# Second norm's rows on ScalarE, one selection round moved, the last groups' softmax and hidden pairs moved

### Which function is being tuned?

```python
h = patches(x) @ W_embed + b_embed + pos_embed          # 32 images, 196 patches
h = concat([h, txt], axis=1)                            # 324 tokens x 256
h = h + retention(layernorm(h), Wq, Wk, Wv, W1, W2, gn_w, gn_b)   # 8 heads, decay mask
xn = layernorm(h)                                       # the second norm
probs = softmax(xn @ gate_w.T, axis=-1)                 # 8 experts
g, m = top_k(probs.transpose(0, 2, 1), 81)              # each expert takes 81 tokens of an image
y = gelu(xn[m] @ w1) @ w2                               # 256 -> 1024 -> 256
h = h + scatter_add(g * y at m)
```

### Which lines change?

ScalarE instead of VectorE writes `xs`, as an activation with scale `rs2` and bias `nb2 = -mean * rs2`; VectorE makes `nb2`. Of the eleven rounds of an inner group one moves from the second image (part 8) to the first (part 4), and so the packing now comes directly behind the second image's first three rounds. The exponential and what follows it are deferred for the last group as for the inner ones; for the group ahead of the last the exponential comes after the fourth block of first products, not the second; the last softmax stands behind more expert work. In the last two groups the leading half of pair 1 is made on VectorE too.

```diff
--- before.py
+++ after.py
@@ -76,9 +76,7 @@
 RQ, RV, RK, RG = 0, 1, 2, 3
 NR = 5
 PASSES = ((0, 0), (1, 0), (0, 1))
-DVE_PAIRS = (3,)
 NH = 3
-ACT_PAIRS = FO // 2 - len(DVE_PAIRS)
 
 
 C_DQ = 0
@@ -113,6 +111,16 @@
     return e // NE
 
 
+def on_vector(e):
+
+    return (1, 3) if group_of(e) >= NG - 2 else (3,)
+
+
+def vector_pairs(e):
+
+    return sum(len(on_vector(k)) for k in range(e))
+
+
 def fetched(e):
 
     return 16 * sum(SIZES[group_of(k)] for k in range(e % 2, e + 1, 2))
@@ -129,7 +137,7 @@
 
 
 QUICK = {"mask": 3, 8: 1, 10: 2, 2: 1, "post": 1, "norm2": 1, 4: ROUNDS}
-CALM = ({"mask": 3, 8: 1, 1: 1, 2: 1, "post": 1}, {"mask": 3, 8: ROUNDS})
+CALM = ({"mask": 3, 8: 1, 1: 1, 2: 1, "post": 1, 4: 1}, {"mask": ROUNDS})
 
 
 def calm(g):
@@ -208,7 +216,7 @@
             put(0, ("index", g - 1))
         put(GAP[12], ("attn", i, 12))
         if i + 1 == FIRST[g + 1]:
-            put(0, ("soft", g))
+            put(GAP_ROUTE if g + 1 == NG else 0, ("soft", g))
     g = NG - 1
     put(GAP_ROUTE, ("turnp", g))
     put(0, ("choose", g, -1))
@@ -301,11 +309,11 @@
             merged += ([("prob", owed)] if ready else [("exp", owed), ("prob", owed)])
             owed, ready = None, False
         merged.append(step)
-        if step[0] == "soft" and 2 <= step[1] < NG - 1:
+        if step[0] == "soft" and 2 <= step[1]:
             owed, ready = step[1], False
         elif step[0] == "soft":
             merged += [("exp", step[1]), ("prob", step[1])]
-        elif owed is not None and not ready and step[0] == "mm1" and step[2] == 1:
+        elif owed is not None and not ready and step[0] == "mm1" and step[2] == (3 if owed == NG - 2 else 1):
             merged.append(("exp", owed))
             ready = True
         elif owed is not None and ready and step[0] == "attn":
@@ -417,6 +425,7 @@
         mv2 = sb("mv2", [P, 3, 2])
         va2 = sb("va2", [P, 3])
         rs2 = sb("rs2", [P, 3])
+        nb2 = sb("nb2", [P, 3])
         xs = sb("xs", [P, 3, D])
         std = sb("std", [P, 3])
         near = sb("near", [P, 3, NE])
@@ -519,8 +528,8 @@
             sem("c_" + n) for n in ("xT_hi", "xT", "q", "k", "rT", "kt", "th", "s2", "s2b", "state"))
         c_scA, c_scB, c_sq, c_ss, c_rg, c_rn, c_oT, c_h2 = (
             sem("c_" + n) for n in ("scA", "scB", "sq", "ss", "rg", "rn", "oT", "h2"))
-        c_st2, c_mv2, c_rs2, c_xs, c_hi, c_lo, c_std, c_near, c_far, c_lg = (
-            sem("c_" + n) for n in ("st2", "mv2", "rs2", "xs", "hi", "lo", "std", "near", "far", "lg"))
+        c_st2, c_mv2, c_rs2, c_nb2, c_xs, c_hi, c_lo, c_std, c_near, c_far, c_lg = (
+            sem("c_" + n) for n in ("st2", "mv2", "rs2", "nb2", "xs", "hi", "lo", "std", "near", "far", "lg"))
         c_soft, c_exp, c_prob, m_pT, c_val, c_top, c_pick, m_iT, c_idx = (
             sem("c_" + n) for n in ("soft", "exp", "prob", "pT", "val", "top", "pick", "iT", "idx"))
         m_g, c_g, c_slout, c_gs = sem("mm_gather"), sem("c_gather"), sem("c_slout"), sem("c_gs")
@@ -1033,6 +1042,13 @@
 
                 def leading_rows(i):
 
+                    act.wait_ge(c_nb2, i + 1)
+                    if i:
+                        act.wait_ge(c_lo, i)
+                    for c in range(3):
+                        last = act.activation(xs[:, c, :], h2[:, i % 2, c, :], ACT.Identity, bias=nb2[:, c:c + 1],
+                                              scale=rs2[:, c:c + 1])
+                    last.then_inc(c_xs, 1)
                     act.wait_ge(c_xs, i + 1)
                     if i >= 2:
                         act.wait_ge(d_xh[i % 2], 32 * (i // 2))
@@ -1047,7 +1063,7 @@
                         .then_inc(c_gelu, 1)
                     if f == FO - 1:
                         load_weights(e + 2, 0)
-                    if f % 2 and f // 2 not in DVE_PAIRS:
+                    if f % 2 and f // 2 not in on_vector(e):
                         act.wait_ge(c_gelu, m + 1)
                         if f == 1 and e >= 2:
                             act.wait_ge(m_2, DH * (e - 1))
@@ -1310,6 +1326,7 @@
                 def post(i):
                     dve.wait_ge(M_W2, i + 1)
                     if i >= 2:
+                        dve.wait_ge(c_xs, i - 1)
                         dve.wait_ge(d_out[i % 2], 32 * (i // 2))
                     dve.tensor_tensor(h2[0:HP, i % 2, 0, :], pa[0:HP, 2, 0:D], h[0:HP, i % 2, 0, :], ALU.add)
                     dve.tensor_tensor(h2[0:HP, i % 2, 1, :].rearrange("p (b d) -> p b d", b=2),
@@ -1326,14 +1343,14 @@
 
                 def second_norm(i):
                     dve.wait_ge(c_mv2, i + 1)
+                    if i:
+                        dve.wait_ge(c_xs, i)
                     inverse_root(mv2[:, :, 1], va2[:, :], rt[:, 0:3], rs2[:, :], 1.0, XS, 9 * i, c_rs2)
                     dve.wait_ge(c_far, i + 1)
                     dve.tensor_tensor(lg[:, :, :, GROUP[i][1]], far[:, :, :],
                                       rs2[:, :].unsqueeze(2).broadcast_to([P, 3, NE]), ALU.mult).then_inc(c_lg, 1)
-                    if i:
-                        dve.wait_ge(c_hi, i)
-                        dve.wait_ge(c_lo, i)
-                    normalise(h2[:, i % 2, :, :], mv2, rs2, xs, c_xs)
+                    dve.scalar_tensor_tensor(nb2[:, :], mv2[:, :, 0], -1.0, rs2[:, :], ALU.mult, ALU.mult)\
+                        .then_inc(c_nb2, 1)
 
                 def softmax(g):
                     n = SIZES[g]
@@ -1417,12 +1434,14 @@
                     q, k, n = (FO * e + f) // 2, f // 2, SIZES[group_of(e)] * CAP
                     hi, pair = hidden(e)[:, 0, f - 1:f + 1, :], h1f[:, q % NH, :, 0:n]
                     scale = wsc[:, e % NE, 1:2]
-                    if k in DVE_PAIRS:
+                    if k in on_vector(e):
+                        if k != 3 and e >= 2:
+                            dve.wait_ge(m_2, DH * (e - 1))
                         dve.wait_ge(c_gelu, 2 * q + 2)
                         dve.tensor_scalar(hi, pair, scale, None, ALU.mult).then_inc(c_hd, 1)
-                        dve.wait_ge(c_hd, len(DVE_PAIRS) * e + DVE_PAIRS.index(k) + 1)
+                        dve.wait_ge(c_hd, vector_pairs(e) + on_vector(e).index(k) + 1)
                     else:
-                        dve.wait_ge(c_hh, ACT_PAIRS * e + k - sum(j < k for j in DVE_PAIRS) + 1)
+                        dve.wait_ge(c_hh, FO // 2 * e - vector_pairs(e) + k - sum(j < k for j in on_vector(e)) + 1)
                     dve.scalar_tensor_tensor(hidden(e)[:, 1, f - 1:f + 1, :], pair, scale, hi, ALU.mult, ALU.subtract)\
                         .then_inc(c_hl, 1)
```

### Where does the old version spend its time?

How to read it: one execution, slowest core, us unless ns; L and a number is a source line. 1 busy time by engine, 2 the same in 40 slices (tenths; PEclk the granted TensorE clock), 3 DMA queues, 4 the chain that set the end, 5 groups by cost and what they waited for, 6 DMA issues and landing times. The chain is left out here.

```text
span 1860.7 us, 38595 instructions
## 1 busy us (share of the span) xinstructions
PE 1646.8 (89%) x15178; PEld 1274.4 (68%) x15178; DVE 1318.9 (71%) x3507; ACT 786.8 (42%) x1486; POOL 759.2 (41%) x598
## 2 busy tenths in 40 slices
PE   3886767668999999999999999999999998889986
PEld 2553656557777777777777777677776776656676
DVE  4788888897688667976687768866887666654332
ACT  1220434334453444444443445444443444355454
POOL 0101323125442564336533654265434652275363
PEclk9998988789999999999999999999999999999999
DMA  9876588749876898788876988598778883466585
GB/s 133 165 173 133 86 201 194 145 139 180 174 174 155 174 195 175 155 163 190 170 160 124 193 182 155 140 187 185 171 165 158 188 179 88 120 171 171 155 242 141
DMA packets 215469, 304.64 MB, mean 164 GB/s; under 512 B 60642, under 2 KB 189882, under 8 KB 196858
## 3 DMA queue, kind: packets, MB, share of 16 engines
q1 hardware_dynamic: 139186, 123.86, 38.5%
q10 hardware_dynamic: 20552, 135.65, 21.9%
q0 software_dynamic: 55552, 42.68, 15.0%
HBM read 242.52 MB, written 59.41 MB: 162 GB/s over the span
## 5 line engine op out<-in xcount | busy, mean ns | idle before, releaser
L905 PE MATMUL pf<-xin,wr 128*128 128x324 f16 (+1 forms) x3456 | 485.5, 289 | 41.9 <-ACT h1f L1046 31.3
L1582 POOL DMA_INDIRECT out_dram<-y,slout x200 | 347.8, 1739 | 400.7 <-ACT y L1074 241.7
L927 PE MATMUL pf<-h,wr 128*128 128x324 f16 (+1 forms) x3456 | 454.2, 288 | 0.4 <-DVE h L1426 0.4
L905 PEld LDWEIGHTS pf<-xin,wr 128*128 128x128 f16 x3456 | 310.8, 98 | 173.8 <-ACT h1f L1046 40.0
L927 PEld LDWEIGHTS pf<-h,wr 128*128 128x128 f16 x3456 | 315.4, 98 | 108.3 <-issue 1.2
L1567 POOL DMA_INDIRECT xg<-x_split,idx x256 | 274.8, 1073 | 239.7 <-DVE idx L1398 152.8
L1046 ACT ACTIVATE h1f<-pf,wsc 128x324 f32<-128x324 f32 (+1 forms) x576 | 278.9, 497 | 198.0 <-PE pf L905 187.6
L1426 DVE SCALAR_TENSOR_TENSOR h<-h1f,wsc,h 128x648 f16<-128x648 f32 (+1 forms) x288 | 250.9, 882 | 157.4 <-ACT h L1054 154.6
L1063 ACT COPY yT<-pf 128x324 f32<-128x324 f32 (+1 forms) x144 | 57.1, 398 | 344.4 <-PE pf L927 344.4
L662 PE MATMUL pa<-we,xt 128*98 128x256 f32 x768 | 175.7, 386 | 0.0
L1054 ACT ACTIVATE h<-h1f,wsc 128x648 f16<-128x648 f32 (+1 forms) x216 | 167.4, 775 | 7.0
(11 more groups left out here) (165 smaller groups left out, 2163.9 us busy)
## 6 DMA issues: line engine op xcount, KB each, us to landing
wr<-w_split ACTq DMA_DIRECT2D x128, 1024.0 KB, 7.3
xt<-in_x_dram SPq DMA_DIRECT2D x160, 196.0 KB
xt<-in_x_dram SPq DMA_DIRECT2D x96, 189.0 KB
w_split<-wr SPq DMA_DIRECT2D x16, 1024.0 KB, 5.3
raw<-in_L_ffn_w_dram SPq DMA_DIRECT2D x24, 512.0 KB, 9.1
xe<-in_x_dram SPq DMA_DIRECT2D x32, 196.0 KB
out_dram<-h SPq DMA_DIRECT2D x32, 196.0 KB
x_split<-xhl SPq DMA_DIRECT2D x32, 196.0 KB
```

The lines of the kernel that those rows point to most:

```text
L905: last = pe.matmul(pf[:, m % 2, 0:n], wr[:, e % 2, 0, wp, o:o + P], xin[:, e % 2, hf, xp, 0:n], start=k == 0, stop=k == 5)
L927: last = pe.matmul(pf[:, 2 + dh, 0:n], wr[:, e % 2, 1, wp, o:o + P], hidden(e)[:, hp, f, :], start=k == 0, stop=k == 3 * FO - 1)
L1582: pool.indirect_dma_start(out=out_rows, out_offset=bass.IndirectOffsetOnAxis(ap=slout[0:n, g % 2, e % NE, c:c + 1], axis=0), in_=y[0:n, e ...
```

### How fast was the old version?

| | before |
|---|---|
| time, median of 3 runs | 1866.9 us |
| profiled execution | 1862.49 us |
| its span | 1860.7 us |
| TensorE matmul busy | 1646.8 us, 89% |
| VectorE busy | 1318.9 us, 71% |
| ScalarE busy | 786.8 us, 42% |
| GpSimd busy | 759.2 us, 41% |
| TensorE busy, 0 to 160 us | 113.16 us |
| TensorE busy, 160 to 500 us | 255.36 us of 340 |
| TensorE busy, 500 to 1300 us | 774.17 us of 800 |
| TensorE busy, 1650 to 1861 us | 182.27 us of 211 |

### What was predicted before the run?

From 500 to 1500 us TensorE was taken as nearly always busy, so savings count only by shortening its waits. 1866.9 - 12 + 1 - 4 - 3 - 7 = 1842, stated as 1844 us, between 1832 and 1859 us.

### What happened to the run time?

Run time went down by 1.1%.

The change took 1846.26 us (median of 4 runs, 1840.96 to 1853.23) against 1867.8 us before (4 runs, 1864.12 to 1869.3): ratio 0.9888, 95% interval 0.9868 to 0.9909. Timed again beside the kernel before, unaltered, it took 1844.76 us (6 runs) against 1869.22 us (17 runs): ratio 0.9864, interval 0.9831 to 0.9896. So the gain is 21 to 25 us.

| | before | after |
|---|---|---|
| profiled execution | 1862.49 us | 1840.96 us |
| its span | 1860.7 us | 1839.2 us |
| TensorE matmul busy | 1646.8 us | 1636.7 us |
| VectorE busy | 1318.9 us | 1306.5 us |
| ScalarE busy | 786.8 us | 828.5 us |

The account below looks back on a forecast made before the run.

Parts of the forecast that it names:

- the moved selection round: Transposition of the picked rows, seven inner groups: TensorE's 2.2 us wait each shrinks by 1.7 us, 12 us in all.
- moving the second norm's rows to ScalarE: Scaling leaves VectorE, 0.9 us an image; counts where TensorE waits for VectorE in the early images, 4 us.
- the softmax edits: Behind the last image: deferring takes 3 us of TensorE's 4.37 us wait for its copy of the gathered rows.
- the pair on VectorE: At the end: TensorE's 12.4 and 2.9 us waits for ScalarE's gelus shrink as gelus come sooner, 7 us.
- 1 us back for where it was put: Round put behind the first image's state: costs 1 us of the 12 us saving.
- the relief counts only in the early images: VectorE's relief helps only in the early images, where TensorE waits for it; 4 us, from 0.9 us an image.
- 4.96 us of idle ScalarE behind the conversion: After converting the leading half at 1480.29, ScalarE stands until the second products; 1.2 us of scaling fits.
- The rival that was written down: Small-factor wait and 1.2 us scaling delay gelus in all 32 images, gain halved: 1893 us; slower given 0.04.
- one pair of two that leaves ScalarE: At the end: one pair of two leaves ScalarE, 0.8 us per large-group expert, less in the last.

### Why was the prediction right in its sum and wrong in its parts?

The forecast was 1844 us, from a sum of 12 us for the moved selection round less 1, 4 us for moving the second norm's rows to ScalarE, 3 us for the softmax edits and 7 us for the pair on VectorE. The change took 1846.3 us. The sum held because the errors lay inside one pair of terms: for the round and the norm together it had 15 us, and together they gave 12 to 14 us, but neither gave anything alone and neither worked as the prediction said. That these errors came out even is luck, as the waits that took their place and the clock were not in the sum.

**The main cause.** The largest part of the gain comes from two parts that only work together. With the moved round and the second norm on ScalarE put into the kernel before, without the other parts, it took 1856.6 against 1868.4 us (ratio 0.9924, 0.9897 to 0.9951), some 12 to 14 of the 21 to 25 us. With the softmax edits added it took 1852.7 us, and with the pair, which makes it the whole change, 1844.8 us. The round alone gave a ratio of 0.9992 (0.9968 to 1.0016), the norm alone 1.0004 (0.9979 to 1.0029). The round alone trades an 11.0 us wait for the packing for 16.9 us of waits for masked scores; with the norm moved as well those are 3.4 us.

**The step that failed: the parts were priced one by one.** The prediction took 1.7 us for the round in each of seven inner groups and 1 us back for where it was put. With the round alone TensorE's wait for the packing between 500 and 1500 us did fall from 11.0 to 1.8 us, 1.8 us in each of five groups, but its wait for masked scores (the attention scores times the decay mask) rose from 2.2 to 16.9 us. VectorE had a round and the second norm's rows to do ahead of the masks, and that alone is not all: the round also pushed a split of hidden values, 0.89 us as a rule, into GpSimd's subtraction, beside which it took 2.16 to 3.37 us. All seven mask waits of 1.7 us or more, 12.9 of the 16.9 us, stand behind such a split. With the round alone 12 splits took over 2 us, with both parts 2. That is the missed term: 1 us was put down, and alone it took the whole gain.

**The norm: right that VectorE's relief pays, wrong where and why.** The prediction said that the relief counts only in the early images. Its use is to make room for the round: with both in, the masks cost 3.4 us. The early stretch, up to image 10, did get shorter too, by 3.4 and 7.5 us in the two traces of the change and by 4.9 us with both parts, against the 4 us forecast; in the whole change without the norm it got shorter by 0.3 us. But with the norm alone it got shorter by only 1.0 us, so there too the two parts go together as far as single traces tell.

**The norm on ScalarE: the gap was read at one image.** The prediction saw 4.96 us of idle ScalarE behind the conversion and let 1.2 us fit in. But where the last image of a group ends, a softmax step falls between first products, and ScalarE makes the rows there, ahead of a gelu. One scaling instruction took 0.587 us (0.4 was the estimate), the three 1.57 us, and TensorE's wait for gelus rose from 6.5 to 14.9 us between 500 and 1500 us. The rival that was written down, a gelu held up by 1.2 us in every image, happened once a group: 1.69 us at five places between 500 and 1500 us, 8.4 us in sum, not 38 us over the kernel. The Trainium skill, "ScalarE: Activation LUTs", section "What ACT_TABLE_LOAD costs", gives 186 ns and 0.833 ns per element, and 93 ns more for each per-partition operand; with scale and bias that is an estimate of 585 ns for 256 elements. By that page the trace agrees, at 587 ns.

**The middle as a whole.** The round's saved 9.2 us were spent on 8.4 us of gelu waits and 2.6 us of mask waits, so in the traces the 997 us from image 10 to image 30 came out 2 us longer. That the two parts together do better than either alone fits the waits and the clock: with either alone TensorE had 7 and 10 waits of 1.6 us or more between 500 and 1500 us and its clock fell to 1.2 GHz 4 and 5 times, with both 6 and 2. Against the one trace of before (5 waits, 1 fall) these counts show no gain. The prediction had no term for the clock. Over the timed runs the median of the mean granted clock was 0.961 or 0.962 before, 0.962 with the round alone, 0.9635 with the norm alone, 0.967 with both and 0.9685 for the whole change in its second set. The time at half clock is 2 x (1 - clock) x time. For the whole change that is 116 us (0.9685 of 1845 us) against 146 us before (0.961 of 1869 us); if TensorE had work in all of the difference, half of it, 15 of the 24 us, is the clock's. For the two parts together it is up to 10 of the 12 to 14 us (0.967 of 1857 against 0.962 of 1868 us). These are upper bounds from the records, not a separate cause: no edit here changes the clock without changing the waits.

The Trainium skill, "TensorE: Matmul & The Clock Gate", section "HAM oscillation — how this bites in real kernels", tells of a kernel where each wait for a DMA transfer between stretches of matmuls throttles the engine, so that the next stretch begins cold. The traces agree in kind and not each time: 24 matmuls took 5.14 us behind a 2.19 us wait and 3.70 us behind one of 0.35 us, but of 76 waits of 1.6 us or more between 500 and 1500 us, in eleven traces, not half had a fall behind them: the falls were 27.

**The pair: mechanism and size right.** 7 us were forecast for making the leading half of pair 1 on VectorE in the last two groups, from 12.4 and 2.9 us of waits for gelus. They fell to 5.0 and 2.4 us, and the whole change without this part took 1852.7 instead of 1844.8 us, 7.9 us. One slip: the prediction speaks of one pair of two that leaves ScalarE, but ScalarE had three, pairs 0 to 2. The sum does not use it.

**The softmax: too few waits were looked at, and the timed size is open.** 3 us were forecast from one wait of 4.37 us. It fell to 1.01 us, and a wait of 4.70 us for the next-to-last group's probabilities went as well, for one of 2.94 us for a gelu. In traces the stretch from image 30 to expert 55 was 8.9 us longer in the whole change without these edits, but the one behind it, to expert 71, 2.8 us shorter; in the kernel before with these edits alone the two were 4.3 us shorter and 2.8 us longer. Both stretches together so give 6.1 and 1.5 us. Timed, the kernel was 2.1 us slower without them, 2.1 us faster with them alone (ratio 0.9993, 0.9971 to 1.0015), and 3.9 us faster where they were added to round and norm (1852.7 against 1856.6 us). Two to four us is what the medians say, none of it clear of the spread between runs; why the stretch behind takes part of the gain back stays open.

**What stays open.** The two parts together gave 12 to 14 us timed, but only 5.5 us between their trace and that of before. The profiled execution of before, 1862.5 us, was 6 us faster than the median of 23 later runs of it, with one fall of the clock in the middle; its mean granted clock was 0.964 against their median of 0.962, which by the reckoning above is up to 4 of the 6 us. A typical execution probably has more falls there, but there is one trace of it, so this is argued and not shown. How much of the moved round's cost is the GpSimd subtraction and how much the mere length of VectorE's work is open too: no run kept the two apart.

### What carries over to other kernels?

Price a move of work by what the freed engine must do next, and test it in pairs: here two moves that gain nothing alone gained 12 to 14 us together, because one made the room that the other needed. When an in-order engine gets more work "in its idle time", look at every place where the step list puts that work, not at one image. On a matmul-bound kernel add up not only how long TensorE waits but in what pieces, and read the granted clock behind each.

### What did the runs show of the hardware that was not expected?

GpSimd's subtraction for the remaining half stretches a VectorE instruction that runs beside it. The timeline of the kernel with the round alone:

```profile
642.81 3.35 DVE L1437 SCALAR_TENSOR_TENSOR h<-h1f,wsc,h 128x648 f16<-128x648 f32 x1 [1.96 <-ACT h L1063]
643.13 2.32 POOL L1553 TENSOR_TENSOR xhl<-xs,xhl 128x768 f16<-128x768 f32 x1
...
647.84 1.13 PE L765 MATMUL pa<-qT,sbd 128*128 128x98 f32 x8 [1.80 <-DVE sc L1230]
```

That split takes 0.89 us as a rule and took 3.35 us over GpSimd's 2.32 us; the masks behind it came late, and TensorE waited 1.80 us. The Trainium skill, "GPSIMD Engine Reference", section "Specifications", says that GpSimd shares its SBUF interfaces with VectorE and contends with instructions that have two SBUF inputs; the trace agrees, this split reads two tiles of SBUF. In these traces such a split cost something only where TensorE was about to need VectorE. The kernel before has five that took over 2 us and no long mask wait behind them; the kernel with the round alone has twelve, and seven such waits; the one with the second norm alone has none. In the kernel after, a split at 632.92 us took 3.39 us and was followed by a 1.84 us wait for the masks. So moving VectorE's work also moves when GpSimd disturbs it.

The same kernel varied by up to 26 us between executions (before, 1859.95 to 1885.92 us over all sets), and the mean granted clock with it: 0.967 in its fastest run and 0.958 in its slowest. By the reckoning above that is up to 18 of the 26 us, with the program unchanged.
